# Another order for the last projections of a two-way Mamba and for the fronts of an encoder layer

## The edit

It moves work and removes none. In the Mamba's start TensorE does the second direction's `x_project` between the two delta products of the first; ScalarE goes from the last softplus straight to the first decay, with the context copy (`ct`) and the copy of C by token behind it; the transposes of C by token become one group with one copy; VectorE clears the edges of the decays before its rotary tables; the first row of B goes ahead of the diagonal products; the rows of the first direction are stored and loaded without waiting for the second. In the encoder both fronts stand ahead of all output products, and the tables of times of f0, a1, x1 and g1 are new.

```diff
@@ turns of bank 7
-        G1_TURNS = [("f", 0), ("wo", 0), ("wo", 1), ("f", 1), ("wo", 2), ("wo", 3), ("tail", 0)] + [
+        G1_TURNS = [("f", 0), ("f", 1)] + [("wo", b) for b in range(4)] + [("tail", 0)] + [
             ("wo", b) for b in range(4, B)] + [("tail", 1)]
@@ tables of times (four of many rows, TensorE's in the encoder; f0, a1, x1 and g1 are all new)
-        "xt": (208.59, 245.56),
+        "xt": (209.24, 231.34),
-        "wo": (238.17, 243.9, 260.17, 271.3, 292.03, 292.95, 296.06, 297.87),
+        "wo": (258.5, 260.95, 263, 274.16, 285.54, 287.01, 289.2, 293.87),
-        "xat": (278.25, 301.91),
+        "xat": (279.06, 297.43),
-        "gate": (286.32, 305.98),
+        "gate": (281.63, 301.49),
@@ sync
-            for d in range(2):
+            def store_rows(d):
                 sp.wait_ge(*mact.at("dts", d))
                 sp.dma_start(BC[2 * DS * d:2 * DS * (d + 1), :], DTS[d][DR:DR + 2 * DS, :]).then_inc(bc_stored[d], 16)
-            for d in range(2):
-                sp.wait_ge(bc_stored[d], 16)
...
+            store_rows(0)
+            sp.wait_ge(bc_stored[0], 16)
             load_b(1)
             load_b(2)
+            store_rows(1)
             for k, n in enumerate(straight):
                 h, d, s = states[n]
+                if d:
+                    sp.wait_ge(bc_stored[1], 16)
@@ vector
             conv(1)
+            for d in range(2):
+                dav = DA[:, d, :, :, :].rearrange("p r c (b t) -> p (r c b) t", b=B // 2)
+                edge = slice(0, 1) if d == 0 else slice(T - 1, T)
+                i = dve.memset(dav[:, :, edge], 0.0)
+            i.then_inc(*mdve.did("edge"))
...
             delta_u(0)
             delta_u(1)
-            for d in range(2):
...
-            i.then_inc(*mdve.did("edge"))
@@ scalar
             low_and_bc(0)
+            u_part(1, 1)
             act.wait_ge(*mpe.at("v0"))
...
-            u_part(1, 1)
-            delta(0)
+            delta(0, 0)
             low_and_bc(1)
-            c_by_token(0)
-            delta(1)
-            c_by_token(1)
-            act.wait_ge(*mpe.at("ct"))
...
+            delta(0, 1)
+            delta(1, 0)
+            delta(1, 1)
             act.wait_ge(*mdve.at("nega"))
             act.wait_ge(*mdve.at("edge"))
...
             decay(0)
+            act.wait_ge(*mpe.at("ct"))
...
+            act.activation(KVT[:, :, 0:M], bank(2, 2)..., ACT.Identity, bias=BCOL[:, 5:6], scale=BCOL[:, 4:5])
             decay(1)
+            act.wait_ge(*mpe.at("c_tok"))
+            act.activation(CTM[:, :, :, :].rearrange("p d b s -> p (d b s)"), bank(4), ACT.Copy).then_inc(*mact.did("c_tok"))
@@ tensor
             dt_project(0, 0)
+            x_project(1)
             pe.wait_ge(*mact.at("zs1", 1))
             dt_project(0, 1)
-            x_project(1)
-            pe.wait_ge(*mact.at("v0"))
-            c_by_token(0)
...
-            pe.wait_ge(*mact.at("c_tok", 0))
-            c_by_token(1)
...
-            mm(PS[:, 7, 0:D], BCOL[:, 3:4].to_broadcast([128, 128]), X0O).then_inc(*mpe.did("x0_bo"))
...
+            pe.wait_ge(*mact.at("delta0", 1))
+            row_b_(0)
+            pe.wait_ge(*mact.at("v0"))
+            pe.wait_ge(ld_w1, 112)
+            mm(PS[:, 5, 0:D], BCOL[:, 3:4].to_broadcast([128, 128]), X0O).then_inc(*mpe.did("x0_bo"))
+            rows_ = slice(DR, DR + 2 * DS)
+            for d in range(2):
+                for b in range(B):
+                    o = 2 * DS * (B * d + b)
+                    i = pe.transpose(PS[:, 4, o:o + 2 * DS], DTS[d][rows_, b * T:(b + 1) * T], IDN[rows_, rows_])
+            i.then_inc(*mpe.did("c_tok"))
+            pe.wait_ge(*mdve.at("diag"))
+            pe.wait_ge(*mact.at("c_tok"))
+            pe.wait_ge(*mdve.at("x0_bo"))
             start_y(0, 0)
-            row_b_(0)
```

More of the change, by code:

```diff
@@ L144 @@
     "pe": {
[L145 to L150, removed]
+        "hg": (None, 0.32, 5.36, 7.08, 13.18, 14.9, 16.62, 18.34, 24.44, 26.16, 27.88, 29.6, 31.33, 35.23, 36.96,
+            40.87, 42.59, 46.5, 49.31, 52.13, 54.94, 58.73, 60.72, 65.6, 67.32, 72.02, 76.35, 78.89, 83.37, 89.77,
+            93.01, 95.87),
@@ L151 @@
+        "y": (8.8, 9.9, 10.99, 12.08, 20.06, 21.16, 22.25, 23.34, 33.05, 34.14, 38.68, 39.77, 44.31, 45.4, 48.22,
+            51.03, 53.85, 56.81, 62.6, 64.51, 69.32, 70.56, 74.01, 75.11, 80.61, 81.98, 86.46, 88.68, 98.6, 100.11,
+            102.99, 104.08),
     },
     "act": {
-        "silu": (3.83, 1.95, 8.3, 6.58, 14.4, 16.12, 17.84, 19.56, 21.28, 25.19, 26.91, 30.82, 36.92, 38.64, 40.36,
-            42.08, 43.81, 47.72, 49.44, 53.35, 57.26, 58.98, 63.04, 65.58, 67.57, 72.55, 74.45, 79.05, 81.22,
-            85.65, 87.65, 92.13),
+        "silu": (0, 4.67, 7.31, 9.03, 15.12, 16.84, 18.57, 20.29, 26.38, 28.11, 29.83, 31.55, 33.27, 37.18, 38.9,
+            42.81, 44.53, 48.44, 51.26, 54.07, 56.89, 60.67, 62.67, 67.65, 69.53, 73.97, 78.3, 81.22, 85.32, 91.72,
+            95.15, 97.81),
@@ L156 @@
     },
     "dve": {
[L158 to L162, removed]
+        "act": (4.61, 5.32, 7.96, 10.12, 15.78, 17.5, 19.22, 21.38, 27.04, 28.76, 30.48, 34.37, 35.46, 40, 41.09,
+            45.63, 48.1, 49.54, 53.73, 57.45, 58.66, 63.97, 65.83, 71.27, 74.04, 75.53, 80.25, 81.93, 86.08, 93.65,
+            95.81, 99.95),
@@ L163 @@
+        "acc": (11.21, 13.4, 22.48, 24.66, 36.15, 41.78, 46.72, 52.35, 59.71, 66.52, 72.31, 76.5, 84.35, 89.99,
+            101.55, 105.55),
     },
@@ L166 @@
     "pe": {
-        "xt": (60.94, 67.35, 78.83, 96.16, 111.38, 124.95, 134.97, 144.06),
-        "qkv": (62.81, 68.59, 81.79, 100.7, 113.06, 126.8, 136.68, 145.69),
[3 rows of a table removed]
-        "out": (76.83, 91.91, 108.55, 121.8, 133.69, 143.09, 153.01, 158.5),
+        "xt": (56.66, 62.45, 76.2, 88.53, 114.52, 128.52, 139.1, 157.18),
+        "qkv": (57.91, 63.69, 78.07, 92.19, 119.63, 129.62, 142.39, 165.41),
[3 rows of a table added]
+        "out": (73.74, 87.56, 101.21, 127.55, 137.96, 152.35, 174.57, 183.53),
     },
     "act": {
[7 rows of a table removed]
[7 rows of a table added]
     },
     "dve": {
-        "stats": (55.34, 54.03, 53.75, 59.08, 102.13, 105.3, 106.84, 102.41),
-        "mv": (57.54, 57.36, 54.31, 59.72, 105.93, 108.96, 111.69, 108.18),
-        "var": (57.87, 57.71, 55.18, 59.95, 106.34, 109.84, 112.15, 108.64),
[10 rows of a table removed]
-        "nmx": (69.51, 76.59, 88.99, 108.8, 121.18, 133.83, 144.29, 153.93),
-        "rz": (72.8, 79.48, 92.48, 110.59, 122.96, 134.92, 145.79, 155.02),
-        "y": (77.75, 92.64, 109.14, 122.61, 134.57, 143.6, 154.09, 159.02),
+        "stats": (54.43, 54.71, 55.66, 55.94, 107.49, 107.21, 111.36, 111.64),
+        "mv": (54.99, 55.16, 56.58, 57.27, 110.66, 107.77, 111.92, 112.09),
+        "var": (55.34, 55.5, 57.11, 58.5, 111.2, 108.12, 113.32, 113.48),
[10 rows of a table added]
+        "nmx": (64.66, 75.37, 87.52, 101.39, 125.89, 139.2, 154.58, 173.62),
+        "rz": (67.9, 77.88, 89.67, 103.54, 127.91, 140.33, 156.42, 176.23),
+        "y": (75.02, 88.05, 102.94, 128.07, 138.51, 152.85, 175.07, 184.92),
     },
     "pool": {
-        "rstd": (58.5, 57.93, 55.39, 60.17, 106.55, 110.06, 112.36, 108.86),
-        "res": (78.15, 93.04, 109.54, 123.01, 134.97, 144, 154.49, 159.42),
+        "rstd": (55.55, 56.12, 57.33, 58.71, 111.65, 108.34, 113.53, 114.1),
+        "res": (75.42, 88.46, 103.34, 128.47, 138.91, 153.25, 175.47, 185.32),
     },
@@ L207 @@
     "pe": {
[14 rows of a table removed]
-        "out": (122.23, 130.66, 157.41, 164.52, 177.11, 190.75, 205.25, 219.32),
[14 rows of a table added]
+        "out": (121.27, 136, 149.33, 163.46, 178.26, 196.34, 205.9, 219.98),
     },
     "act": {
[11 rows of a table removed]
[11 rows of a table added]
     },
     "dve": {
-        "stats": (79.63, 93.49, 111.87, 123.99, 135.76, 144.65, 155.76, 159.87),
-        "mv": (79.97, 93.82, 112.31, 124.32, 136.63, 144.98, 156.1, 160.2),
-        "var": (80.2, 94.05, 112.54, 124.55, 136.86, 145.21, 156.33, 160.43),
[12 rows of a table removed]
-        "res": (123.7, 132.1, 158.73, 165.84, 178.5, 192.14, 206.57, 220.64),
+        "stats": (76.22, 88.9, 103.79, 128.92, 140.05, 154.74, 175.92, 187.14),
+        "mv": (78.04, 89.24, 104.12, 129.25, 141.66, 155.08, 176.39, 188.48),
+        "var": (78.27, 89.47, 104.35, 129.48, 141.89, 156.58, 176.62, 188.71),
[12 rows of a table added]
+        "res": (122.67, 137.87, 150.91, 164.85, 179.8, 197.65, 207.22, 221.29),
     },
     "pool": {
-        "rstd": (80.41, 94.27, 112.93, 124.77, 137.07, 145.43, 156.54, 160.65),
[3 rows of a table removed]
+        "rstd": (78.48, 89.68, 104.57, 129.7, 142.1, 156.79, 176.83, 189.1),
[3 rows of a table added]
     },
@@ L263 @@
     "pe": {
[12 rows of a table removed]
-        "xat": (278.25, 301.91),
-        "gate": (286.32, 305.98),
[12 rows of a table added]
+        "xat": (279.06, 297.43),
+        "gate": (281.63, 301.49),
     },
     "act": {
-        "xt": (209.41, 246.38),
```

(102 more changed lines are left out.)

## The program it belongs to

```python
def _mamba(x, ...):                                  # once per direction; DI 256, DS 16, DR 64
    xh, z = split(x @ in_proj.T)
    xc = silu(conv(xh))
    dt, Bm, Cm = split(xc @ x_proj.T)
    delta = softplus(dt @ dt_w.T + dt_b)
    h_t = h_(t-1) * exp(delta * A) + (delta * xc) * B_t      # a scan over 128 steps
    y = einsum(h_t, C_t) + xc * D
    return (y * silu(z)) @ out_proj.T

def _L1_ffn_ref(x, ...):
    x = conv1d(x) + conv_b
    q, k, v = split(x @ wqkv.T + bqkv)               # 16 heads of 8
    x = layernorm(x + softmax(q @ k.T / sqrt(8)) @ v @ wo.T + bo)
    probs = softmax(x @ gate_w + gate_b)
    return layernorm(x + sum_e(probs_e * (relu(x @ w1_e + b1_e) @ w2_e + b2_e)))
```

## The kernel as it stood

| | us |
|---|---|
| median of 3 runs | 744.22 (742.8 to 748.77) |
| the profiled execution | 743.24 |
| its span | 741.5 |
| TensorE, matmuls | 656.0 busy (88%) |
| VectorE | 479.9 (65%) |
| ScalarE | 418.0 (56%) |
| GpSimd | 243.3 (33%) |

### Its profile

How to read it: one execution, slowest core, us unless ns; L and a number is a source line. 1 busy time by engine, 2 the same in 40 slices (tenths; PEclk the granted TensorE clock), 3 DMA queues, 4 the chain that set the end, 5 groups by cost and what they waited for, 6 DMA issues and landing times.

```text
span 741.5 us, 12628 instructions
## 1 busy us (share of the span) xinstructions
PE 656.0 (88%) x4606; PEld 445.1 (60%) x4606; DVE 479.9 (65%) x1012; ACT 418.0 (56%) x965; POOL 243.3 (33%) x202
## 2 busy tenths in 40 slices
PE   4996888888888799969999999999989779999995
PEld 2443545555455567745566777877655556777774
DVE  5949999999898678844466786653366762113113
ACT  3766878878687067712226576756567743434341
POOL 2037888878786533200010122310043430000000
PEclk9987999999999779979999999999989998999998
DMA  7032423324330560000000000000000000000000
GB/s 235 7 91 64 116 76 95 122 62 121 67 88 19 199 282 1 2 1 1 1 0 1 1 1 1 3 1 1 2 1 1 2 2 1 0 1 1 15 1 14
DMA packets 14640, 31.57 MB, mean 43 GB/s; under 512 B 2307, under 2 KB 5235, under 8 KB 13939
## 3 DMA queue, kind: packets, MB, share of 16 engines
q1 hardware_dynamic: 14579, 30.77, 13.4%
HBM read 29.98 MB, written 0.79 MB: 41 GB/s over the span
## 4 chain that ended last, share of the span: by engine, by line
PE 56%; DVE 22%; issue 12%; ACT 7%; POOL 2%; DMA 0%; DVEq 0%; POOLq 0%; SPq 0%; ACTq 0%
PE ps L1699 48%; DVE arena L849 11%; DVE ps L842 3%; ACT ps L1525 3%; PE ps L2203 2%; ACT w_f L1539 1%; ACT arena L1562 1%; PE ps L1811 1%; PE ps L1930 1%; PE ps L2083 1%; PE ps L2084 1%; DVE arena L987 1%; DMA consts<-in_consts 0%; DVE arena L995 0%; PE ps L1869 0%
## 5 line engine op out<-in xcount | busy, mean ns | idle before, releaser
L1699 PEld LDWEIGHTS ps<-w_f,arena 128*128 128x128 f32 (+2 forms) x1064 | 110.2, 173 | 43.7 <-issue 37.3
L1699 PE MATMUL ps<-w_f,arena 128*128 128x128 f32 (+2 forms) x1064 | 117.9, 283 | 2.8 <-DVE arena L1243 1.5
L1562 ACT ACTIVATE arena<-ps 128x512 f32<-128x512 f32 (+4 forms) x140 | 66.0, 502 | 63.2 <-PE ps L1699 19.2
L849 DVE TENSOR_TENSOR_SCAN arena<-ps,w_f 128x1024 f32<-128x1024 f32 x40 | 89.3, 2266 | 1.0 <-PE ps L1699 0.8
L1692 ACT ACTIVATE arena<-ps,cols 128x512 f32<-128x512 f32 x64 | 43.6, 686 | 64.3 <-PE ps L1699 64.3
L1699 PE MATMUL ps<-arena 77*32 77x128 f32 (+7 forms) x808 | 71.8, 344 | 3.6 <-ACT arena L1446 1.1
L1811 PEld LDWEIGHTS ps<-consts,arena 128*128 128x128 f32 x320 | 36.5, 144 | 60.6 <-DVE arena L849 31.2
L1811 PE MATMUL ps<-consts,arena 128*128 128x128 f32 x320 | 50.9, 283 | 23.0 <-DVE arena L849 11.6
L1070 DVE SCALAR_TENSOR_TENSOR arena<-ps,arena 128x128 f32<-128x128 f32 x64 | 18.0, 344 | 81.1 <-PE ps L1699 81.1
L1327 POOL TENSOR_TENSOR arena<-arena 128x1024 f32<-128x1024 f32 x24 | 57.4, 2390 | 35.1 <-DVE arena L849 35.1
L1539 ACT ACTIVATE w_f<-ps,c_by_token 128x256 f32<-128x256 f32 x120 | 49.9, 467 | 31.0 <-PE ps L1811 29.0
(11 more groups left out here) (285 smaller groups left out, 1260.0 us busy)
## 6 DMA issues: line engine op xcount, KB each, us to landing
w_f<-b_c_rows SPq DMA_DIRECT2D x40, 256.0 KB, 3.6
arena<-b_c_rows SPq DMA_DIRECT2D x24, 256.0 KB, 4.3
w_f<-in_w_f SPq DMA_DIRECT2D x1, 4548.0 KB
w_f<-in_w_f SPq DMA_DIRECT2D x1, 3072.0 KB, 10.8
rows<-in_rows SPq DMA_DIRECT2D x1, 1216.0 KB, 9.3
w_m<-in_w_m SPq DMA_DIRECT2D x1, 1088.0 KB, 5.9
w_m<-in_w_x SPq DMA_DIRECT2D x1, 1024.0 KB, 12.9
residual<-in_x SPq DMA_DIRECT2D x1, 512.0 KB, 3.9
```

The costliest lines, as they stand in the source:

```text
L849: dve.tensor_tensor_scan(HB[n % RING].rearrange("p c n -> p (c n)")[:, way], decay[:, way], added[:, way], 0.0, ALU.mult, ALU.add).then_in ...
L1562: act.activation(dst, src, func, **k).then_inc(*L_["act"].did(step, n))
L1699: return pe.matmul(out_, lhs, rhs, start=start, stop=stop, **k)
```

## Expected

VectorE was taken to bound the scan stage and TensorE, apart from its gaps, the encoder. From 744.2 us, 3.5 for the Mamba's start and 4 for the encoder's gaps were subtracted, giving 736.7 us, range 731 to 741.5.

## Measured

New time over old: 0.985, so faster.

The changed kernel takes 731.61 us (median of four runs, 730.12 to 733.78) beside 743.51 for the kernel before (741.59 to 748.77): a ratio of 0.985, with a 95% interval of 0.981 to 0.989. Timed once more, beside other runs of the kernel before, it took 729.82 beside 742.09 (0.983, 0.980 to 0.986). It is faster by some 12 us, 1.6%.

The account below looks back on a forecast made before the run.

Parts of the forecast that it names:

- The Mamba's start, forecast 3.5 us: Front before the scans: first state product 4.2 us earlier, perhaps 0.7 us lost again, so 3.5 us saved.
- Two waits: Mamba's start: Exp table load released early, starting near 49; VectorE's 2.48 us wait for the row of B gone.
- The first step that failed: Mamba's start: VectorE's first state product starts near 51.3 instead of 55.50, 4.2 us earlier.
- The second step that failed: Scan stage: VectorE sets the pace, busy 24.58 of 25 us, so an earlier first scan ends the stage equally earlier.
- The 0.7 us that the forecast took off again: Mamba's start: perhaps 0.7 us lost to token transposes and diagonal products standing ahead of the next row of B.
- The encoder, forecast 4 us out of 12 us of gaps: Encoder, 543 to 613 us: with both fronts first, 4 us of TensorE's some 12 us of gaps go.
- the tail: Encoder's end: output products at 604 to 609 close up; first half's gate, at 598.83, no longer holds the bank late.
- One condition of the forecast: Encoder: with both fronts first, scores of the second half are ready earlier; no size of its own.
- The other side: Overlapped stages: new gaps or a longer clock fall cost 8 us more than saved, ending at 745; no separate chance.

## Looking back

### Why the prediction came out where it did

The forecast was 7.5 us of gain, 736.7 us, with a range from 731 to 741.5; the kernel gained 11.9 and took 731.6, just inside the range, and 729.8, just outside it, when it was timed again. The main cause of the gain is the new order of the queues in the interleaved stages (the first mixture of experts, the attentions, the encoder): with the new tables and turns alone the kernel took 733.5 us beside 742.8. The Mamba's new start alone took 738.5 beside 742.1. Two terms of about the forecast size came in, and one that the forecast did not have.

**The Mamba's start, forecast 3.5 us: the time fits, the reasons do not.** With the old tables the new start measured 3.6 us less in one comparison (ratio 0.996, 0.994 to 0.998) and 5.4 in another (0.991, 0.988 to 0.995). Two waits went as forecast: the Exp table followed the last softplus at once, and VectorE no longer waited 2.48 us for the row of B.

The first step that failed: the first state product was to start 4.2 us earlier. In the two traces it started 2.89 us earlier, and TensorE's clock in the trace before accounts for that, not the new order. Counted from TensorE's first delta product, it came after 16.95 us in the changed kernel. With the old start it came after 19.75 us in the profile before, where the granted clock fell to 0.50 at 47 us, but after 16.79 in the kernel with the new tables alone, where the clock was full until 54 us. First the two lines of that kernel, then the changed one's:

```profile
36.48 3.70 PE L1699 MATMUL ps<-normed_t,dt_w_t 64*128 64x512 f32 x8
53.27 1.23 DVE L842 TENSOR_TENSOR ps<-arena,ps 128x1024 f32<-128x1024 f32 x1 [2.04 <-PE ps L1699]
...
35.66 1.98 PE L1701 MATMUL ps<-normed_t,dt_w_t 64*128 64x512 f32 x4
52.61 1.23 DVE L849 TENSOR_TENSOR ps<-arena,ps 128x1024 f32<-128x1024 f32 x1
```

So at a full clock the new order brought the first state product no earlier. What the forecast left out are VectorE's last two delta products. The rows of B now arrive sooner, GpSimd's first product with them starts at 45.64 us instead of 49.35, and it runs beside these two: they took 3.02 and 3.38 us, and 1.22 each when GpSimd was made to wait for them. The Trainium skill, page "SBUF — State Buffer", section "SBUF: two separate sides", says that a VectorE operation with two SBUF inputs and a GpSimd operation that reads SBUF share a port pair, which the one that starts first holds for its whole instruction; the trace agrees, 1.22 us against 3.02 and 3.38.

The second step that failed: "the stage ends earlier by what its first scan starts earlier". With GpSimd made to wait (727.6 us for the kernel beside 742.0, not surely faster than the change without it), the first scan started 4.05 us earlier than in the changed kernel, and the last one 0.53 earlier; counted from the first delta product that is 3.4 us and nothing (196.56 us to the last scan, 196.42 in the changed kernel). At the start of the scans TensorE is on the path as well. It stood idle for 2.76 us until ScalarE had copied C by token; then four products with the diagonal took 3.75 us and the next row of B 2.07, at a granted clock near 0.5, close to the lower level of 1.2 GHz, where at a clock of 1.00 they took 1.93 and 1.12. VectorE waited for it for 1.82 and 3.11 us.

What the new start did gain shows further on. From the first delta product to the last scan it took 196.3 to 196.6 us in the three profiles with the new start, and in the five with the old one 197.0 twice, 199.4, 200.0 and 200.5; the last two are those where the clock fell at 45 and 47 us, during the delta products. So the new start was worth 0.4 to 0.8 us against the first two of these, some 3 against the third and some 4 against the last two. That the whole came to about 3.5 us is luck as far as the forecast's mechanism goes, and one pair of traces gives the start's worth only to about 3 us. The 0.7 us that the forecast took off again, for the transposes and diagonal products ahead of the next row of B, did not show: VectorE does not wait there in the changed kernel. What clock each untraced execution had there is not on record.

**The encoder, forecast 4 us out of 12 us of gaps: the size was right, the place was wrong.** The stretch from the first scores to the last transposes went from 73.20 to 68.81 us, and the encoder's table and turns alone took the kernel from 741.95 to 738.11. The forecast pointed at the tail, where the gate held the PSUM bank late and the output products ran singly. But with the gate and two output products moved forward in the table, and the fronts left in place, the kernel took 742.81 us beside 742.84: nothing. The waits of the last batch (1.45 and 3.64 us) stayed in the changed kernel at 1.52 and 3.27. One condition of the forecast did come true: the second half's first scores come 29.9 us behind the encoder's first scores instead of 36.0. What it changed shows in the stretches ahead of the last scores and behind them, before and after (length, then TensorE busy):

```profile
539.36:593.45 54.09, 44.97 (x519) 29.89 (x519) 37.99 (x82) 38.74 (x100) 23.49 (x28) 0.94 0.01 1
593.45:612.56 19.11, 13.40 (x242) 10.24 (x241) 12.19 (x34) 8.16 (x20) 6.77 (x13) 0.93 0.01 2
...
531.99:585.32 53.33, 47.71 (x591) 32.49 (x591) 40.58 (x85) 40.34 (x104) 24.98 (x29) 0.94 0.01 2
585.32:600.80 15.48, 9.97 (x169) 7.67 (x169) 10.37 (x31) 6.33 (x16) 5.62 (x13) 0.95 0.01 2
```

Ahead of the last scores TensorE's idle time fell from 9.12 to 5.62 us; behind them it stayed, 5.71 and 5.51. In what was won TensorE does work that stood behind the last scores before (13.40 us there, now 9.97), so the end comes 3.63 us sooner behind them. The other profiles repeat it: 9.1 to 9.4 us of idle ahead of the last scores in the four with the encoder's old order, 5.3 to 5.7 in those with the new one. Whether the place of the fronts or the other rows of the table did it was not tried apart.

**The term that was missing: 2.9 us at the start of the first mixture of experts, and 0.8 between there and the encoder.** The forecast read the new tables only in the encoder. The tables of before sent the mixture's unit 1 to ScalarE ahead of unit 0, although TensorE made unit 0 first; the Silu table load, 1.28 us, stood behind unit 1, and TensorE idled 2.82 us. With units 0 to 3 in their natural order, and nothing else changed, the kernel took 738.32 us beside 741.95 and the idle was gone. The row with that idle was in the profile's list of costliest groups, one wait of 2.8 us for VectorE, in a stage that seemed full because TensorE was busy 67.18 of 70 us. The 0.8 us were not tried by themselves, and of the 9.4 us of all new tables about 2 lie in neither this part nor the encoder's (3.6 and 3.8 us when tried alone).

**The other side, an end at 745 by new gaps or a longer fall of the clock, did not come.** The reordered stages opened no gap of weight: from 380 to 540 us TensorE was busy 157.14 of 160 us before, and 157.93 in the matching window after. Behind the encoder the last mixture is 0.36 us longer.

### What to carry to other kernels

Where engines go through fixed queues, look for a place where one engine's order differs from its supplier's, above all at the first item of a new function, whose table load waits in the same queue: here that was worth 2.82 us of idle. When a stage is bound by one engine, list each of that engine's waits by name, the single 2.8 us ones too, in all the stages that a new order touches. An earlier start is worth what the next engine lets through: after moving a start, read when the stage reaches its steady period, not when its first instruction runs. And before a gain is read from one pair of traces, count both from an event ahead of the change and compare the granted clock there: 2.89 us became nothing here.

### What was not expected of the hardware

The same code started its scans in different ways from one execution to the next. With the old start, the second of the last two delta products took 2.87 and 2.14 us in two profiles, where GpSimd's product had begun 0.6 and 1.3 us ahead of it, and 1.22 or 1.23 us in three, where GpSimd began after it. A GpSimd product alone took 2.33 us (4.67 for two), so what was left of it plus 1.22 us gives, as an estimate, 3.0 and 2.2: VectorE's product took about the rest of GpSimd's and then its own time. The first scan moved between 52.96 and 57.93 us.

TensorE's granted clock fell to 0.50 at places that shift with the execution: with the same old start the first fall came near 45, 47, 55, 55 and 55 us in five profiles. By the rows of the kernel before, TensorE had not idled for long ahead of the fall near 47 us: from 37.57 on it ran with one wait of 0.50 us. Where the fall came at 45 and 47 us, the eight matmuls of the second direction's delta products took 5.31 and 4.57 us instead of 3.70.
